# Repeated TensorE matmuls in the layer norms of a two-layer block, and the score maxima of head 0 issued twice

**Trace summary.** How to read it: one execution, slowest core, us unless ns; L and a number is a source line. 1 busy time by engine, 2 the same in 40 slices (tenths; PEclk the granted TensorE clock), 3 DMA queues, 4 the chain that set the end, 5 groups by cost and what they waited for, 6 DMA issues and landing times.

```text
span 4796.9 us, 91914 instructions
## 1 busy us (share of the span) xinstructions
PE 4137.5 (86%) x25482; PEld 1738.6 (36%) x25482; DVE 3845.5 (80%) x6782; ACT 2758.0 (57%) x3778; POOL 1871.2 (39%) x2912
## 2 busy tenths in 40 slices
PE   1899999797889999978878999988797999997978
PEld 1322222364522222245542222225463222222655
DVE  6699999484689999767459999958665999994946
ACT  1388888423448888832344888872243688886224
POOL 0244444441034444543113444445402344444520
PEclk8699999998879999998987999999897899998989
DMA  2422221100142222010033222201003322221000
GB/s 93 111 40 44 44 48 35 43 0 3 65 98 48 48 48 48 22 40 0 11 92 78 48 48 47 45 13 37 0 21 109 61 44 43 48 48 36 10 0 19
DMA packets 107185, 208.09 MB, mean 43 GB/s; under 512 B 21776, under 2 KB 76960, under 8 KB 93904
## 3 DMA queue, kind: packets, MB, share of 16 engines
q1 hardware_dynamic: 106704, 202.26, 18.0%
HBM read 141.90 MB, written 59.24 MB: 42 GB/s over the span
## 4 chain that ended last, share of the span: by engine, by line
DVE 39%; PE 33%; issue 18%; POOL 3%; DMA 2%; DVEq 2%; ACT 1%; SPq 1%; POOLq 0%; ACTq 0%; PEldq 0%
DVE arena L819 23%; PE ps L865 8%; PE ps L804 4%; PE ps L801 3%; PE ps L1638 2%; PE ps L1609 2%; DVE arena L234 2%; DVE arena L225 2%; DVE arena L235 1%; PE ps L1484 1%; PE ps L1502 1%; PE ps L1493 1%; DVE arena L241 1%; PE ps L1642 1%; PE ps L1617 1%
## 5 line engine op out<-in xcount | busy, mean ns | idle before, releaser
L819 DVE TENSOR_REDUCE arena<-ps 128x1 f32<-128x512 f32 x4096 | 2548.1, 682 | 100.0 <-PE ps L804 56.0
L947 ACT ACTIVATE arena<-ps 128x1024 f32<-128x1024 f32 x2048 | 1982.3, 1023 | 383.6 <-PE ps L848 222.9
L865 PE MATMUL ps<-arena 128*32 128x512 f32 x8192 | 1097.7, 608 | 11.5 <-POOL arena L979 11.0
L801 PE MATMUL ps<-arena 48*128 48x512 f16 (+3 forms) x2560 | 880.8, 364 | 87.7 <-DMA arena<-qk_rows 21.5
L977 POOL TENSOR_TENSOR arena<-arena,mask 128x128 f32<-128x128 f32 x1024 | 468.7, 458 | 1098.4 <-ACT arena L947 1086.2
L804 PE MATMUL ps<-arena 48*128 48x512 f16 (+3 forms) x2304 | 813.4, 366 | 60.5 <-DVE arena L819 17.5
L848 PE MATMUL ps<-arena 49*128 49x512 f16 (+3 forms) x2304 | 539.2, 345 | 16.1 <-ACT arena L947 14.2
L804 PEld LDWEIGHTS ps<-arena 48*128 48x128 f16 x2304 | 218.5, 95 | 891.3 <-DVE arena L819 847.6
L852 PE MATMUL ps<-arena 49*128 49x512 f16 (+3 forms) x2560 | 530.4, 349 | 1.5 <-ACT arena L947 1.5
L979 POOL TENSOR_TENSOR arena<-arena 128x128 f32<-128x128 f32 x1024 | 465.6, 455 | 80.2
L801 PEld LDWEIGHTS ps<-arena 48*128 48x128 f16 x2560 | 227.7, 95 | 667.7 <-DVE arena L819 623.0
(11 more groups left out here) (204 smaller groups left out, 4569.4 us busy)
## 6 DMA issues: line engine op xcount, KB each, us to landing
arena<-qk_rows SPq DMA_DIRECT2D x256, 256.0 KB, 6.1
qk_rows<-arena SPq DMA_DIRECT2D x64, 512.0 KB, 3.3
arena<-qk_rows SPq DMA_DIRECT2D x256, 128.0 KB, 6.4
nd_dram<-osb SPq DMA_DIRECT2D x256, 64.0 KB
X<-in_L_attn_x SPq DMA_DIRECT2D x16, 512.0 KB, 4.1
arena<-in_decay SPq DMA_DIRECT2D x4, 2048.0 KB, 7.9
arena<-inv_dram SPq DMA_DIRECT2D x32, 256.0 KB
arena<-nd_dram SPq DMA_DIRECT2D x16, 512.0 KB
```

What stands on the lines that cost most here:

```text
L801: last = nc.tensor.matmul(bank[:, 0:edge], rows_of(s[QF], c, slice(P * qb, P * (qb + 1))), rows_of(s[KR], c, slice(c * CH, c * CH + edge)) ...
L819: nc.vector.tensor_reduce(mx4[:, h % 2, qb, c:c + 1], ps[:, bank_of(*use), :], AX, ALU.max).then_inc(mx_read, 1)
L865: last = nc.tensor.matmul(ps[32 * c:32 * c + 32, 7, :], vst[h % SETS][:, kb, :], prob_of(h, kb)[:, c * CH:(c + 1) * CH], start=(kb == 0), ...
L947: nc.scalar.activation(prob_of(h, kb)[:, half * 2 * CH:(half + 1) * 2 * CH], ps[:, 2 * half:2 * half + 2, :].rearrange("p a n -> p (a n)") ...
```

**Starting point.**

| what | before |
|---|---|
| time, median of 3 runs | 4795.65 us |
| time of the profiled execution | 4798.74 us |
| its span on the core | 4796.9 us |
| mean granted clock of TensorE | 0.926 of full speed |
| TensorE busy | 4137.5 us (86%) |
| VectorE busy | 3845.5 us (80%) |
| ScalarE busy | 2758.0 us (57%) |
| GpSimd busy | 1871.2 us (39%) |
| chain that ended last, largest line | VectorE's reduction of the maxima, L819, 23% |

**Computes.**

```python
xn = _layernorm(x, axis=-1)
# layer 0: attention with 16 heads of 16 columns
q = xn @ Wq;  k_rec = ((xn @ Wk + xn @ Wv) @ W_down_kv) @ W_up_k
scores = einsum('bhqd,bhkd->bhqk', heads(q), heads(k_rec)) * scale
scores = scores * decay            # exp(-1e-4 * |i - j|)
attn = softmax(scores, axis=-1)
...
x = x + attention(xn) + fp4_ffn(xn)
xn = _layernorm(x, axis=-1)
x = x + linear_attention(xn) + ternary_ffn(xn)   # layer 1
```

**Modification.** A new helper issues matmuls of two slices of the weights `wfc`, which are in fp16 and stay in SBUF, into bank 7, where nobody reads them. It is called for 30 of them at the start of each layer norm, and for one behind the transposes of each tile. The maxima of head 0, and the first three row blocks of head 1, that stand in the projection stage are issued twice into the same bank, with the same operands; the semaphore is raised by the second. The outputs are unchanged.

```diff
+        def again(bank, times, cols=CH):
+            for _ in range(times):
+                nc.tensor.matmul(ps[:, bank, 0:cols], wfc[:, 0, 0:P], wfc[:, 1, 0:cols], start=True, stop=True)
+
         def norm_tensor(pe, n):
+            again(7, 30)
             settle(pe)
             with pe.Fori(0, NT // 2) as i:
                 for u in range(2):
...
                     last.then_inc(xt_ready, 1)
+                    again(7, 1)
...
             for qb in range(NT):
                 for c in range(NC):
-                    maxima_tensor(pe, b, 0, qb, c)
+                    maxima_tensor(pe, b, 0, qb, c, 2)
...
             for qb in range(AHEAD):
                 for c in range(NC):
-                    maxima_tensor(pe, b, 1, qb, c)
+                    maxima_tensor(pe, b, 1, qb, c, 2)
...
-        def maxima_tensor(pe, b, h, qb, c):
+        def maxima_tensor(pe, b, h, qb, c, times=1):
...
+            for _ in range(times):
+                if edge:
+                    last = nc.tensor.matmul(bank[:, 0:edge], ...)
+                if edge < CH:
+                    last = nc.tensor.matmul(bank[:, edge:CH], ...)
             last.then_inc(mx_ready, 1)
```

More of the change, by code:

```diff
@@ L799, in maxima_tensor @@
             bank = ps[:, bank_of(*use), :]
[L800 to L805, removed]
+            for _ in range(times):
+                if edge:
+                    last = nc.tensor.matmul(bank[:, 0:edge], rows_of(s[QF], c, slice(P * qb, P * (qb + 1))),
+                                            rows_of(s[KR], c, slice(c * CH, c * CH + edge)), start=True, stop=True)
+                if edge < CH:
+                    last = nc.tensor.matmul(bank[:, edge:CH], rows_of(s[QR], c, slice(P * qb, P * (qb + 1))),
+                                            rows_of(s[KF], c, slice(c * CH + edge, (c + 1) * CH)), start=True, stop=True)
             last.then_inc(mx_ready, 1)
```

**Forecast.** The prediction took VectorE to pace the norms' tile loop and the maxima, with TensorE at half clock. Gains of 12, 10 and 16 us summed to about 38 us, giving 4758 us, between 4728 and 4800.

**Effect.** Run time stayed within half a per cent, down by 0.28%.

The kernel with the change takes 4783.76 us, the median of ten runs (4780.41 to 4787.56). The kernel before, run beside it, takes 4796.76 us; one of its ten runs took 5793.93 us and is left out of the ratio as a slow one. The ratio is 0.9972, with a 95% interval of 0.9962 to 0.9982: faster by 0.28%, or 13 us, where 38 us were forecast.

A forecast was written before the change was run, and what follows sets the result against it.

The forecast's parts named there:

- 12 for the norms: Layer norms' tile loops: transposes at doubled clock save at most 0.28 us per tile pair, about 12 us over eight norms.
- 10 for the projections behind them: Sixteen projection matmuls behind the norm: from 0.63 us average towards 0.48, 2.4 us per batch, 10 us.
- 16 for the maxima and the start of the heads: Head 0's maxima and first head steps: 2 us per batch each from a risen clock, together 16 us.
- TensorE becomes the limit and is never idle, and I expect the clock to rise for that; it then stays up: Maxima of head 0, issued twice at half clock: the clock rises and holds with TensorE 78% busy, worth 2 us per batch.
- 78% late in the heads: Late stretch of the heads: TensorE's busy share there, taken as enough for the clock to stay up among the maxima.
- The other side: Doubled maxima: clock does not rise or falls back, four batches lose 100 us or more, about 4885 us; slower chance 0.14.
- the 30 matmuls delay nothing: Start of each layer norm: the 30 extra matmuls run while VectorE makes its statistics, so they cost no delay.
- the tile loop gets shorter: Layer norm tile loop: four transposes take 1.12 us at half clock; halved, at most 0.28 us saved per tile pair.

**Why the prediction was wrong.**

The kernel became 13 us faster instead of 38 because one of the two parts of the change loses time. With the repeated matmuls of the norms alone the kernel took 4769.87 us, 25.6 less than before; with the doubled maxima alone it took 4809.0, 13.5 more. The forecast of 38 us was the sum of 12 for the norms, 10 for the projections behind them and 16 for the maxima and the start of the heads. In the traces these three gave 7.7, 10.9 and -13.6 (-11.7 in the stretch of the maxima, -1.9 in the heads), and 8.7 came from a stretch that was not in the sum. That the time is below that of the kernel before and in the range of 4728 to 4800 is therefore in part luck.

**The step that failed: "TensorE becomes the limit and is never idle, and I expect the clock to rise for that; it then stays up".** The first half came true where other matmuls stand among the maxima: TensorE is shown busy 20.00 us of 20.00 there. The clock did not rise; it is 0.50 throughout, as before. It doesn't stay up either: with 22 matmuls of 128 rows ahead of the maxima these began at full clock, and it was back at 0.50 some 4 to 6 us later, with one issue as with two. The prediction read "busy" in the page as what the clock goes by, and took 78% late in the heads, at full clock, as proof that less would do. The same trace had the counterexample: 17.18 of 20 us busy, 86%, at half clock among the maxima. The 78% came from a stretch of other matmuls and did not carry over to these. Why the clock stays at half under them is open.

The Trainium skill, "TensorE: Matmul & The Clock Gate", Part 1, says that activity of TensorE is what releases its clock from half rate. The matmuls in the norms bear that out: 30 of them took 8.29 us where they began at half clock and 6.63 us where they began at full, and the tile loop behind those that took 8.29 us ran at 1.00. Among the maxima the traces don't bear it out, as long as activity is read as TensorE's busy time.

**What replaced the gain: a wait of VectorE for TensorE.** The prediction forecast 16 us won from the maxima and the start of the heads; the stretch that holds the maxima lost 11.7 us, about 2.9 us per batch. At half clock TensorE has the second issues to do besides the queries, keys and values, and two row blocks take 7.59 us instead of 6.95; VectorE's wait for them grows from 0.88 to 1.28 us. In the second batch the half in which other matmuls stand among the maxima grew from 30.2 to 32.8 us, which is all of that batch's loss of 2.5. With the maxima issued twice and the norms untouched the 7.59 and the 1.28 us are the same, so the norms have no part in it. The heads still begin at half clock: in the four batches it rose 2 to 5 us behind their first product of values, and 2 to 6 us behind it before.

**The other side was priced too high.** For a clock that doesn't rise the prediction named 4885 us, by taking TensorE's busy time to grow by more than half. The condition came true and the price was 13.5 us, not 100 or more. The chunks of scores take turns between two groups of rows of the array (0 to 47 and 64 to 111), and matmuls in different groups overlap: among the doubled maxima at half clock the second of two issues in one group starts 0.40 us behind the first, and the first in the other group 0.20 us behind that. In the half with maxima alone fifty-six issues passed in 17.05 us, 0.30 us each, so a doubled maximum takes 0.609 us, hardly more than the 0.601 that VectorE took for each before. When a matmul of all 128 rows, which leaves no group free, took the place of the first of the two issues, the starts were 0.54 us apart, the stretch of the maxima grew by 153.6 us and the kernel took 4925.96 us: a loss of the size that the prediction had named, in another kernel. The Trainium skill, "TensorEngine Tiling (Array Packing)", Key Properties, says that different tiles of the array can load and multiply in parallel; the 0.30 against 0.54 us agree with it, though no run separates this from what a change of shape from one matmul to the next may cost.

**The norms' terms.** Of the norms the prediction said that the 30 matmuls delay nothing, since they run beside VectorE's statistics, and that the tile loop gets shorter. The sixteen projection matmuls behind the first norm fell from 10.06 to 7.11 us, and the stretch from them to the maxima by 10.9 us in four batches, where 10 were forecast: right. The norms themselves were put at 12 us and gave 7.7 (5.2 for the first ones, 2.5 for the second ones). The 30 delayed the loop in one of eight norms, by 0.3 us. The loop did get shorter, from 1.54 to 1.32 us for two tiles in a first norm at full clock, and from 1.44 to 1.20 in a second one. In the second norms the matmuls ended early, and TensorE waited 3.45 us for VectorE ahead of the loop, as its timeline after shows:

```profile
1083.75 6.63 PE L533 MATMUL ps<-wfc 128*128 128x512 f16 x30 [0.66 <-DVEq L181]
1093.83 0.44 PE L543 MATMUL ps<-ident,xn 128*128 128x128 f32 x2 [3.45 <-DVE xn L502]
...
1095.02 0.69 PE L543 MATMUL ps<-ident,xn 128*128 128x128 f32 x2
1095.51 0.63 PE L533 MATMUL ps<-wfc 128*128 128x512 f16 x1
1095.93 0.63 PE L543 MATMUL ps<-ident,xn 128*128 128x128 f32 x2
```

The transposes of a tile go from 0.44 to 0.69 us there: the clock is at half from 1094.93 to 1098.35, and in that stretch the extra matmul of each tile stands in the way, so that two tiles take up to 1.71 us, more than before the change. That is why a second norm won 0.6 us and a first one 1.3 on average. Two of the four first norms had such a fall too and won 0.9 us each, the other two 1.7. In all six norms with a fall the clock came back inside the loop, which the transposes alone never brought about (0.50 throughout, in all eight norms before). So the one matmul behind each tile can raise it in that loop; what the 30 are worth beside it was not timed.

**What was not forecast.** From the second attention to the end of a batch the kernel after takes 8.7 us less over four batches, and 8.9 less with the norms' part alone. With the maxima's part alone it was 3.2: the last batch won 4.1 and the others lost 0.9 together. The granted clock shows where this comes from. Some 78 us into that stretch the clock of the kernel before falls to half for 3.4 us in each of the first three batches, and so it does with the doubled maxima alone; with the norms' part it doesn't. The same stretch of the first batch, before and after:

```profile
1181.00:1191.00 10.00, 8.33 (x40) 5.42 (x41) 5.64 (x12) 3.36 (x7) 0.00 (x0) 0.83 0.01 2
1183.50:1193.50 10.00, 8.13 (x47) 5.26 (x48) 6.40 (x13) 4.05 (x8) 0.00 (x0) 1.00 0.01 2
```

In the last batch of the profiled execution before, this fall and one some 20 us into the stretch last 6.8 us instead of 3.4. That batch won 4.4 us in the kernel after and 4.1 without any change of the norms, so about half of the 8.7 us can't be put down to the norms. Why the fall goes away when the norms are changed was not tried.

**What to carry to other kernels.**

Before work is added to keep TensorE's clock up, look in the trace for a stretch of the same matmuls, in the same shape and pace, and read the granted clock there; a high busy share beside a clock of 0.50 is a warning that more of the same may not help, as it didn't among these maxima. Extra matmuls cost little where TensorE waits for another engine, as in the norms here (25.6 us won); among matmuls that other engines wait for they were paid at half clock (13.5 us lost). A change in two parts should be timed in its two parts: half of this one's gain was lost inside it.

**What the runs showed of the hardware.**

TensorE can be shown busy without a gap and stay at half clock: 10.00 us of 10.00 at 0.50 in four windows in a row of the kernel with a 128-row matmul ahead of each maximum, in which VectorE was busy 5.5 to 6.7 us of 10. The clock can also fall from 1.00 to 0.50 while TensorE is shown busy without a gap, as it did 4 to 5 us into the doubled maxima that began at full clock (the last idle moment before, of 0.35 us, lay about 3 us back). What the clock does go by was not settled: filling the array's rows in every second matmul was not enough to raise it among the maxima, while 30 such matmuls, back to back, did raise it in the norms, and so did one such matmul after every two transposes. The busy time of a profile can't tell an array that is full from one in which 48 of 128 rows work: at half clock a matmul of either kind with 512 columns is shown with 0.61 us.
